# Tokens stage of an attention-and-experts kernel: two low parts on GpSimd, transposing form for two turns, loops written out

## The chip, the cores and the metric

The kernel runs on one core of a Trainium2 chip. The metric is the device time of one execution in microseconds (us).

## The reference, cut to what matters

For x of 4 x 2048 tokens with 256 features, the result is x + attention(xn) + experts(xn), with xn the layer-normalised x, everything in float32:

```python
x = L0_attn_x
xn = _layernorm(x, axis=-1)
x = x + _L0_attn_ref(xn, ...) + _L0_ffn_ref(xn, ...)

# attention: 16 heads of 16, softmax over 0.5 * dot + 0.5 * helical
q = x @ Wq.T + bq; k = x @ Wk.T + bk; v = x @ Wv.T + bv
q_hel = einsum('bshd,hed->bshe', qh, Whel) + bhel    # k_hel alike, both normalised in pairs
attn = softmax(alpha * dot + (1.0 - alpha) * helical, axis=-1)

# experts: one shared and eight routed, the best two of eight by sqrt(softplus(logits))
shared = silu(X @ sW1 + sb1) @ sW2 + sb2
activation = sqrt(softplus(logits))
top_vals, top_idx = top_k(activation, 2)
hdn = silu(einsum('nd,edh->enh', Xf, rW1) + rb1)
y = einsum('enh,ehd->end', hdn, rW2) + rb2
routed = einsum('ne,end->nd', combine, y)
```

## The kernel before, in words

There are three stages one after another: `tokens` (layer norm, projections, router, experts), `attention` (64 heads, one after another) and `project` (output projection and sum). Each has a block in which every engine runs its own instruction list, tied together by semaphores.

**Tokens.** 16 tiles of 512 tokens, in 4 batches of 4 tiles. Batches 0 and 3 are written out and batches 1 and 2 are one hardware loop (`Fori(1, B - 1)`) on each of the five engines. Products are made nearly exact with operands split in two: a rounded high part and a low part that is the rest; three of the four products are computed (high x high, low x high, high x low).

In one tile TensorE, in this order: projects Q (`project_qk(0)`, `(1)`), projects V and router logits for four groups of 128 tokens (line 351, into two PSUM banks in turn; the third group waits until VectorE has taken the first, `vr_out`), projects K (`project_qk(2)`, `(3)`), then runs the second layer of the experts of the *previous* tile (lines 367 to 380), with `turn_gate` of this tile (line 358, the gates transposed as a product with the identity) before its last quarter, and then the first layer of this tile's nine experts (line 351), with the transposes of the next tile's normalised x (line 341) behind expert 4.

ScalarE applies silu to each expert's output (`silu`, line 287, into `hid`, a ring of six slots; so output n waits until the low part of output n-6 is made, `hid_lo_ready`) and rounds it to its high part (`round_hid`, line 294). It also rounds q, k and x (`round_qk`, `round_xt`) and copies the turned gates out of PSUM (`copy_gate_t`, line 281).

SyncE issues the DMAs of a tile in a fixed order: the stores of q and k parts and of V (lines 191, 195), the store of the gates to `GS` (line 200), and after it has landed two loads that broadcast them to all partitions (`gate_b`, line 203), the store of `y`, and the load of x.

VectorE's order is written out by hand in its `batch` (from line 539 on): take V and logits of four groups (`take_vr`, lines 478 and 480), the router's steps, with the last three low parts of the previous tile between them (`low_hid`, line 504), low parts of q and k, ranks and gates (lines 583 to 591), statistics and normalising of the next tile, `take_y`, the low part of output 0; then, once the broadcast gates have landed: `weigh_hid` (line 500) of outputs 1 to 3, `low_xt` (line 466), and for e = 4 to 8 in turn `weigh_hid(e)` and `low_hid(e - 3)`.

GpSimd has little to do: a square root by `pow` for the router (line 243) and the reciprocal root of the variance (lines 233 and 235). `hid_lo` has one slot for each of nine outputs and no second set; the second layer of a tile reads it in the next tile.

**Attention.** For each head TensorE makes scores (line 920), ScalarE their exponentials (line 859), TensorE weighs V (line 932). Once per head a row of maxima is turned by a product with the identity (`turn_maxima`, line 981).

Of the kernel before, what the change touches and what calls it, by code (L numbers as in the profile page):

```python
# [7 lines left out]
F32 = mybir.dt.float32  # L8
# [9 lines left out]
NX = NE + 1  # L18
# [33 lines left out]
def tokens(nc, a):  # L52

    with ExitStack() as ctx:
# [57 lines left out]
            sem("mean_ready"), sem("rstd_ready"), sem("xn_ready"), sem("xt_ready"), sem("xt_hi_ready"), sem("xt_lo_ready"))  # L112
        const_ready, vr_ready, vr_out, qk_ready, qk_hi_ready, qk_lo_ready = (
            sem("const_ready"), sem("vr_ready"), sem("vr_out"), sem("qk_ready"), sem("qk_hi_ready"), sem("qk_lo_ready"))
        hidden_ready, silu_done, gated, hid_hi_ready, hid_lo_ready, y_mm, y_ready = (
            sem("hidden_ready"), sem("silu_done"), sem("gated"), sem("hid_hi_ready"), sem("hid_lo_ready"), sem("y_mm"), sem("y_ready"))
        router_step, exp_ready, log_ready, soft_ready, active_ready, gate_ready, gate_t_ready, gate_t_out = (
            sem("router_step"), sem("exp_ready"), sem("log_ready"), sem("soft_ready"), sem("active_ready"),
            sem("gate_ready"), sem("gate_t_ready"), sem("gate_t_out"))
# [10 lines left out]
        ROUTER_STEPS = 9  # L130
        LATE_IN = 5 * 16
        LATE_LOWS = 3
        QK_OUT = 8 * 16
        T = B * TILES

        with nc.Block() as block:

            @block.sync
            def _(sp):
# [68 lines left out]
                            store_y(t - 1)  # L208

                batch(0, True, False)  # L210
                with sp.Fori(1, B - 1) as b:
                    batch(b, False, False)
                batch(B - 1, False, True)
                store_y(T - 1)
# [5 lines left out]
            @block.gpsimd  # L220
            def _(pool):
                pool.memset(powers[:, 0, :], -0.5)
                pool.memset(powers[:, 1, :], 0.5)
                pool.memset(eps[:, :], LN_EPS)
                pool.memset(gate[:, :, :], 1.0)
                pool.memset(gate_s[:, :].bitcast(F32), 0.0)
                pool.memset(a["b2_split"][:, :].bitcast(F32), 0.0).then_inc(const_ready, 1)
                pool.wait_ge(const_ready, 1)

                def rstd_of(t, j):  # L230

                    pool.wait_ge(mean_ready, t + 1)
                    pool.tensor_tensor(mean_var[:, j % 2, :, 1], mean_var[:, j % 2, :, 1], eps[:, :], ALU.add).then_inc(ln_step, 1)
                    pool.wait_ge(ln_step, t + 1)
                    pool.tensor_tensor(rstd[:, j % 2, :], mean_var[:, j % 2, :, 1], powers[:, 0, 0:SUB], ALU.pow).then_inc(rstd_ready, 1)

                rstd_of(0, 0)

                def batch(b, last):
                    for j in range(TILES):  # L240
                        t = b * TILES + j
                        pool.wait_ge(soft_ready, t + 1)
                        pool.tensor_tensor(active[:, :, :].rearrange("p s e -> p (s e)"), softplus[:, :, :].rearrange("p s e -> p (s e)"),
                                           powers[:, 1, :], ALU.pow).then_inc(active_ready, 1)
                        if not (last and j == TILES - 1):
                            rstd_of(t + 1, j + 1)

                batch(0, False)
                with pool.Fori(1, B - 1) as b:
                    batch(b, False)  # L250
                batch(B - 1, True)

            @block.scalar
            def _(act):
                def round_xt(t, j):
                    act.wait_ge(xt_ready, t + 1)
                    act.activation(xt_hi[:, j % 2].rearrange("p c t -> p (c t)"), ps_t.rearrange("p c t -> p (c t)"),
                                   ACT.Copy).then_inc(xt_hi_ready, 1)

                def round_w(part):  # L260
                    lo, hi = W_PARTS[part]
                    act.wait_ge(w_in[part], 16)
                    for c in range(EC):
                        last = act.activation(a["w_hi"][:, c, lo:hi], w_raw[:, c, lo:hi], ACT.Copy)
                    last.then_inc(w_hi_ready, 1)

                round_w(0)
                round_xt(0, 0)
                round_w(1)
                act.wait_ge(bias_in, 32)  # L270

                def round_qk(t, m):
                    act.wait_ge(qk_ready, t * 4 + m + 1)
                    if m == 0:
                        wait(act, qk_out, t * QK_OUT)
                    act.activation(qk_hi[:, m, :], ps_qk[m], ACT.Identity, bias=a["bqk_sb"][:, m:m + 1]).then_inc(qk_hi_ready, 1)

                def copy_gate_t(t):
                    act.wait_ge(gate_t_ready, t + 1)
                    wait(act, gate_out, t * 16)  # L280
                    act.activation(gate_t[:, :], ps_v[0:NE, 0, :], ACT.Copy).then_inc(gate_t_out, 1)

                def silu(t, j, e):
                    act.wait_ge(hidden_ready, t * NX + e + 1)
                    if not isinstance(t, int) or t * NX + e >= RING:
                        act.wait_ge(hid_lo_ready, t * NX + e + 1 - RING)
                    act.activation(hid[:, (j * NX + e) % RING, :], ps_a[:, e % 2, :], ACT.Silu, bias=a["b1_sb"][:, e:e + 1]).then_inc(silu_done, 1)  # L287

                def round_hid(t, j, e):
                    if e == 0:  # L290
                        act.wait_ge(silu_done, t * NX + 1)
                    else:
                        act.wait_ge(gated, t * NE + e)
                    act.activation(hid_hi[:, e, :], hid[:, (j * NX + e) % RING, :], ACT.Copy).then_inc(hid_hi_ready, 1)

                def batch(b, first, last):
                    for j in range(TILES):
                        t = b * TILES + j
                        round_qk(t, 0)
                        round_qk(t, 1)  # L300
                        act.preload_act_table_set(LN_SET)
                        act.wait_ge(router_step, t * ROUTER_STEPS + 1)
                        act.activation(ex[:, :, :], absl[:, :, :], ACT.Exp, scale=-1.0).then_inc(exp_ready, 1)
                        act.wait_ge(router_step, t * ROUTER_STEPS + 2)
                        act.activation(logs[:, :, :], one_ex[:, :, :], ACT.Ln).then_inc(log_ready, 1)
                        round_qk(t, 2)
                        round_qk(t, 3)
                        act.preload_act_table_set(SILU_SET)
                        if not (first and j == 0):
                            copy_gate_t(t)  # L310
                        if first and j == 0:
                            act.wait_ge(late_in, LATE_IN)
                        silu(t, j, 0)
                        round_hid(t, j, 0)
                        for e in range(1, 5):
                            silu(t, j, e)
                        if first and j == 0:
                            copy_gate_t(t)
                        if not (last and j == TILES - 1):
                            round_xt(t + 1, j + 1)  # L320
                        for e in range(5, NX):
                            silu(t, j, e)
                            round_hid(t, j, e - 4)
                        for e in range(5, NX):
                            round_hid(t, j, e)

                batch(0, True, False)
                with act.Fori(1, B - 1) as b:
                    batch(b, False, False)
                batch(B - 1, False, True)  # L330

            @block.tensor
            def _(pe):
# [20 lines left out]
                def turn_gate(t):  # L354
                    pe.wait_ge(gate_ready, t + 1)
                    pe.wait_ge(vr_out, (t + 1) * SUB)
                    for s in range(SUB):
                        mm = pe.matmul(ps_v[:, 0, s * P:(s + 1) * P], gate[:, s, :], a["ident_sb"][:, :], start=True, stop=True)
                    mm.then_inc(gate_t_ready, 1)

                def bias(t, s):
# [8 lines left out]
                def second_layer(t, s):  # L370

                    out = ps_y[:, s // 2, (s % 2) * E:(s % 2 + 1) * E]
                    for e in range(NX):
# [2 lines left out]
                        pe.matmul(out, hid_hi[:, e, s * P:(s + 1) * P], w2_hi[:, e, :], start=False, stop=False)  # L376
                        pe.matmul(out, hid_hi[:, e, s * P:(s + 1) * P], w2_lo[:, e, :], start=False, stop=False)  # L377
                        if s == 0:
                            pe.wait_ge(hid_lo_ready, t * NX + e + 1)
                        mm = pe.matmul(out, hid_lo[:, e, s * P:(s + 1) * P], w2_hi[:, e, :], start=False, stop=(e == NX - 1))  # L380
                    if s % 2:
                        mm.then_inc(y_mm, 1)
# [51 lines left out]
                                    transpose_x(t + 1)  # L434

                batch(0, True, False)
                with pe.Fori(1, B - 1) as b:
                    batch(b, False, False)
                batch(B - 1, False, True)
                for s in range(SUB):  # L440
# [4 lines left out]
            def _(dve):  # L445
# [93 lines left out]
                def batch(b, first, last):  # L539
                    for j in range(TILES):  # L540
# [76 lines left out]
                            low_xt(t + 1, j + 1)  # L617
                        for e in range(4, NX):
                            weigh_hid(t, j, e)
                            low_hid(t, j, e - 3)  # L620

                batch(0, True, False)
                with dve.Fori(1, B - 1) as b:
                    batch(b, False, False)
                batch(B - 1, False, True)
                for e in range(NX - LATE_LOWS, NX):
# [30 lines left out]
def attention(nc, a, every_key):  # L657

    run = "again_" if every_key else ""
    with ExitStack() as ctx:  # L660
# [68 lines left out]
        with nc.Block() as block:  # L729
# [181 lines left out]
            def _(pe):  # L911
# [65 lines left out]
                def turn_maxima(h, helicals):  # L977

                    pe.wait_ge(best_ready, h + 1)
                    pe.wait_ge(hel_out, helicals)  # L980
                    pe.matmul(ps_h[0:TB, 0:P], best[:, :], a["ident_sb"][:, :], start=True, stop=True).then_inc(shift_ready, 1)  # L981

                for e in range(NHEL):
                    helical(0, e, 0, 1, first_banks[e])
# [395 lines left out]
```

## Time and profile before

| | us |
|---|---|
| median of three runs | 3795.6 (3795.21 to 3795.62) |
| the profiled execution, its own time | 3792.73 |
| its span, first to last instruction | 3790.6 |
| TensorE busy in it | 3687.7 (97%) |
| VectorE busy in it | 2840.3 (75%) |
| ScalarE busy in it | 2590.3 (68%) |
| GpSimd busy in it | 115.7 (3%) |
| mean granted clock of TensorE | 0.989 of full speed |

The share of an engine is its busy time over the span, over all stages together. The tokens stage takes about 640 us, attention 3020 to 3070 us with its first head, the projection 75 us. Records of TensorE's matmuls are pipelined, so they overlap; the pitch from start to start tells what one costs.

### The profile page before, as it was taken

To read this page: it belongs to the slowest core of one execution; us is meant where nothing else is said; L and a number is where in the kernel's file an instruction comes from. 1 tells how busy PE (TensorE), PEld (TensorE's weight loads), DVE (VectorE), ACT (ScalarE), POOL (GpSimd) and SP (SyncE) were. 2 spreads that over 40 slices of the span, in tenths; PEclk is the share of its full clock that TensorE was granted. 3 is DMA by queue.
4 is the path that set the end of the run, shared out by engine and by line. 5 is a ranking of instruction groups with operands and counts; after the bars stand their busy time and mean duration, and the time that the engine had idled before them with its cause. 6 is when DMAs were issued, how large, how long until landed. Compare 5 with 4: busy or idle time off the path is not lost. (4 is left out here: it accounts for less than half of the span.)

```text
span 3790.6 us, 62221 instructions
## 1 busy us (share of the span) xinstructions
PE 3687.7 (97%) x21474; PEld 2650.2 (70%) x21474; DVE 2840.3 (75%) x3875; ACT 2590.3 (68%) x2796; POOL 115.7 (3%) x62
## 2 busy tenths in 40 slices
PE   7999997899999999999999999999999999999997
PEld 6888886566666666666666666666666666666665
DVE  6766665777777777777777777777777777777753
ACT  4454544677777777777777777777777777777770
POOL 1212120000000000000000000000000000000000
PEclk9999998899999999999999999999999999999999
DMA  7654544655555555555555555555555555555556
GB/s 216 199 159 142 165 142 123 122 112 111 111 111 111 111 111 111 111 111 111 111 111 111 111 111 111 111 111 111 111 111 111 111 111 111 111 111 111 111 125 213
DMA packets 291774, 467.33 MB, mean 123 GB/s; under 512 B 66700, under 2 KB 157354, under 8 KB 281322
## 3 DMA queue, kind: packets, MB, share of 16 engines
q1 hardware_dynamic: 283242, 457.85, 52.4%
q10 hardware_dynamic: 8448, 8.39, 0.7%
q8 instruction: 49, 0.80, 0.1%
q14 instruction: 35, 0.29, 0.0%
HBM read 180.63 MB, written 83.10 MB: 70 GB/s over the span
## 5 line engine op out<-in xcount | busy, mean ns | idle before, releaser
L859 ACT ACTIVATE sb_probs<-ps_attention 128x1024 f32<-128x1024 f32 x2048 | 1970.5, 1028 | 710.4 <-PE ps_attention L920 640.7
L920 PE MATMUL ps_attention<-sb_qa,sb_ka 128*128 128x512 f32 x4096 | 1301.7, 399 | 5.3 <-issue 5.3
L920 PE MATMUL ps_attention<-sb_qb,sb_kb 114*128 114x512 f32 x4096 | 1288.6, 396 | 0.0
L920 PEld LDWEIGHTS ps_attention<-sb_qa,sb_ka 128*128 128x128 f32 x4096 | 766.9, 190 | 280.9 <-issue 112.3
L932 PE MATMUL ps_attention<-sb_probs,sb_v_ones 128*32 128x512 f32 x8192 | 916.2, 593 | 0.0
L920 PEld LDWEIGHTS ps_attention<-sb_qb,sb_kb 114*128 114x128 f32 x4096 | 775.8, 189 | 180.3
L932 PEld LDWEIGHTS ps_attention<-sb_probs,sb_v_ones 128*32 128x32 f32 x8192 | 355.0, 110 | 454.4 <-issue 252.9
L1040 DVE COPY sb_q_own<-ps_attention 128x512 f32<-128x512 f32 x128 | 88.1, 688 | 172.5 <-PE ps_attention L952 172.5
L1147 DVE RECIPROCAL sb_o_sum<-sb_o_sum 128x512 f32<-128x512 f32 x64 | 214.6, 3353 | 2.2
L287 ACT ACTIVATE sb_hid<-ps_tokens,sb_b_sb 128x512 f32<-128x512 f32 x144 | 99.3, 689 | 130.1 <-PE ps_tokens L351 105.1
L351 PE MATMUL ps_tokens<-sb_xt_hi,sb_w_hi 128*128 128x512 f32 x416 | 167.7, 403 | 8.6 <-issue 3.5
L351 PE MATMUL ps_tokens<-sb_xt_lo,sb_w_hi 128*128 128x512 f32 x416 | 165.7, 398 | 0.0
L351 PE MATMUL ps_tokens<-sb_xt_hi,sb_w_lo 128*128 128x512 f32 x416 | 165.7, 398 | 0.0
L380 PE MATMUL ps_tokens<-sb_w_hi,sb_hid_lo 128*128 128x256 f32 x576 | 163.5, 284 | 1.8 <-DVE sb_hid_lo L504 1.8
L376 PE MATMUL ps_tokens<-sb_w_hi,sb_hid_hi 128*128 128x256 f32 x576 | 164.1, 285 | 0.0
L377 PE MATMUL ps_tokens<-sb_w_lo,sb_hid_hi 128*128 128x256 f32 x576 | 163.3, 284 | 0.0
L1112 DVE TENSOR_SCALAR sb_shift_hi<-ps_attention 16x128 fp32r<-16x128 f32 x64 | 17.8, 279 | 183.9 <-PE ps_attention L981 183.9
L1100 DVE TENSOR_REDUCE sb_row_max<-ps_attention 128x4 f32<-128x512 f32 (+1 forms) x192 | 154.5, 861 | 0.0
L1040 DVE COPY sb_q_mate<-ps_attention 128x512 f32<-128x512 f32 x128 | 88.5, 692 | 83.8 <-PE ps_attention L952 83.8
L1134 DVE COPY sb_o_sb<-ps_attention 128x512 f32<-128x512 f32 x64 | 44.3, 692 | 141.5 <-PE ps_attention L932 141.5
L500 DVE TENSOR_TENSOR sb_hid<-sb_hid,sb_gate_b 128x512 f32<-128x512 f32 x128 | 85.1, 687 | 84.0 <-DMA sb_gate_b<-GS 84.0
L952 PE MATMUL ps_attention<-sb_q_src,sb_hel_w 112*128 112x512 f32 x256 | 103.5, 407 | 25.3 <-DMA sb_q_src<-QS 12.5
(160 smaller groups left out, 4248.8 us busy)
## 6 DMA issues: line engine op xcount, KB each, us to landing
sb_ka<-sb_k_high SPq DMA_DIRECT2D x256, 256.0 KB, 4.4
sb_gate_b<-GS SPq DMA_DIRECT2D x32, 1024.0 KB, 6.4
sb_qa<-sb_q_high SPq DMA_DIRECT2D x128, 256.0 KB, 3.8
sb_qb<-sb_q_high SPq DMA_DIRECT2D x128, 256.0 KB, 4.6
sb_qa<-sb_q_low SPq DMA_DIRECT2D x128, 256.0 KB, 5.2
sb_kb<-sb_k_low SPq DMA_DIRECT2D x128, 256.0 KB, 5.4
sb_q_src<-QS SPq DMA_DIRECT2D x128, 128.0 KB, 5.5
sb_k_src<-KS SPq DMA_DIRECT2D x128, 128.0 KB, 2.5
```

Source lines behind the costliest of these rows:

```text
L287: act.activation(hid[:, (j * NX + e) % RING, :], ps_a[:, e % 2, :], ACT.Silu, bias=a["b1_sb"][:, e:e + 1]).then_inc(silu_done, 1)
L351: mm = pe.matmul(out, lhs[l](c), rhs[r](c), start=(k == 0), stop=(k == len(terms) - 1))
L376: pe.matmul(out, hid_hi[:, e, s * P:(s + 1) * P], w2_hi[:, e, :], start=False, stop=False)
L377: pe.matmul(out, hid_hi[:, e, s * P:(s + 1) * P], w2_lo[:, e, :], start=False, stop=False)
L380: mm = pe.matmul(out, hid_lo[:, e, s * P:(s + 1) * P], w2_hi[:, e, :], start=False, stop=(e == NX - 1))
L859: act.activation(probs[:, tb % GROUP, half * HALF:(half + 1) * HALF], ps_s[:, BUF[k], :], ACT.Exp, scale=0.125).then_inc(exp_done, 1)
L920: mm = pe.matmul(ps_s[:, BUF[k], c * 512:(c + 1) * 512], rows[K][s][0:depth, tb * P:(tb + 1) * P], rows[Q][s][0:depth, at:at + 512], start ...
L932: mm = pe.matmul(ps_o[32 * c:32 * c + 32, :], v_ones[:, s, V_SLOT[tb], :], probs[:, tb % GROUP, c * 512:(c + 1) * 512], start=(tb == 0), s ...
L952: pe.matmul(ps_h if out is None else out, hel_w[:, mine, :], src[:, chunk * 512:(chunk + 1) * 512], start=True, stop=True).then_inc(hel_re ...
L1040: dve.tensor_copy(dst[:, :].rearrange("p (q i) -> p q i", q=2)[:, :, chunk * 256:(chunk + 1) * 256], bank.rearrange("p (i q) -> p q i", q= ...
L1100: dve.tensor_reduce(row_max[:, 0, :].rearrange("p (q r) -> p r q", q=2)[:, blk:blk + blks, :], bank.rearrange("p (r q t) -> p r q t", q=2, ...
L1147: dve.reciprocal(o_sum[:, :], o_sum[:, :]).then_inc(o_step, 1)
```

## The change

- In the tokens stage the low parts of outputs 2 and 4 (`POOL_LOWS`) of every tile are made by GpSimd instead of VectorE, behind its other two jobs of the tile, after a wait on the previous tile's second layer (`y_mm`, since `hid_lo` has one set) and on the rounding (`hid_hi_ready`). They have a semaphore of their own, `pool_lo_ready`, and `low_done` picks the right one for ScalarE's silu and TensorE's second layer.
- `turn_gate` and `turn_maxima` use `pe.transpose` instead of a matmul with the identity.
- The hardware loop over batches 1 and 2 is a Python loop on all five engines, so the code of four batches is straight.

```diff
+        POOL_LOWS = (2, 4)
+        OWN_LOWS = [e for e in range(NX) if e not in POOL_LOWS]
+
+        def low_done(eng, t, e):
+            if e in POOL_LOWS:
+                eng.wait_ge(pool_lo_ready, t * len(POOL_LOWS) + POOL_LOWS.index(e) + 1)
+            else:
+                eng.wait_ge(hid_lo_ready, t * len(OWN_LOWS) + OWN_LOWS.index(e) + 1)
+
...
-                with sp.Fori(1, B - 1) as b:
+                for b in range(1, B - 1):
                     batch(b, False, False)
...
                         if not (last and j == TILES - 1):
                             rstd_of(t + 1, j + 1)
+                        wait(pool, y_mm, 2 * t)
+                        for e in POOL_LOWS:
+                            pool.wait_ge(hid_hi_ready, t * NX + e + 1)
+                            pool.tensor_tensor(hid_lo[:, e, :], hid[:, (j * NX + e) % RING, :], hid_hi[:, e, :].bitcast(F32),
+                                               ALU.subtract).then_inc(pool_lo_ready, 1)
...
                     act.wait_ge(hidden_ready, t * NX + e + 1)
-                    if not isinstance(t, int) or t * NX + e >= RING:
-                        act.wait_ge(hid_lo_ready, t * NX + e + 1 - RING)
+                    if t * NX + e >= RING:
+                        low_done(act, (t * NX + e - RING) // NX, (t * NX + e - RING) % NX)
...
-                        mm = pe.matmul(ps_v[:, 0, s * P:(s + 1) * P], gate[:, s, :], a["ident_sb"][:, :], start=True, stop=True)
+                        mm = pe.transpose(ps_v[:, 0, s * P:(s + 1) * P], gate[:, s, :], a["ident_sb"][:, :])
...
                         if s == 0:
-                            pe.wait_ge(hid_lo_ready, t * NX + e + 1)
+                            low_done(pe, t, e)
...
                             weigh_hid(t, j, e)
-                            low_hid(t, j, e - 3)
+                            if e - 3 not in POOL_LOWS:
+                                low_hid(t, j, e - 3)
...
-                    pe.matmul(ps_h[0:TB, 0:P], best[:, :], a["ident_sb"][:, :], start=True, stop=True).then_inc(shift_ready, 1)
+                    pe.transpose(ps_h[0:TB, 0:P], best[:, :], a["ident_sb"][:, :]).then_inc(shift_ready, 1)
```

## Rows read from the trace of the kernel before

**Rows 1.** The page: span, busy time of each engine.
```profile
span 3790.6 us, 62221 instructions
...
PE 3687.7 (97%) x21474; PEld 2650.2 (70%) x21474; DVE 2840.3 (75%) x3875; ACT 2590.3 (68%) x2796; POOL 115.7 (3%) x62
```

**Rows 2.** Windows: the attention loop; length, busy us and count by engine, clock, DMA.
```profile
690.00:3714.00 3024.00, 3016.71 (x17498) 2056.97 (x17496) 2355.36 (x2770) 2276.41 (x2327) 0.00 (x0) 1.00 0.52 111
```

**Rows 3.** TensorE's waits, whole run: total us, times, longest.
```profile
PE ps_tokens L351 <- DVE sb_logit L480: 13.5, 14, 2.1
```

**Rows 4.** TensorE's timeline in tile 9: start, us, instruction, idle before and releaser.
```profile
397.47 0.28 PE L351 MATMUL ps_tokens<-sb_w_lo,sb_xt_hi 128*128 128x264 f32 x1
399.09 0.39 PE L351 MATMUL ps_tokens<-sb_w_hi,sb_xt_hi 128*128 128x264 f32 x1 [1.34 <-DVE sb_logit L480]
```

**Rows 5.** VectorE's timeline in the same tile.
```profile
389.50 1.90 DVE L500 TENSOR_TENSOR sb_hid<-sb_hid,sb_gate_b 128x512 f32<-128x512 f32 x3 [5.76 <-DMA sb_gate_b<-GS]
...
392.44 0.68 DVE L500 TENSOR_TENSOR sb_hid<-sb_hid,sb_gate_b 128x512 f32<-128x512 f32 x1
...
397.94 0.69 DVE L504 TENSOR_TENSOR sb_hid_lo<-sb_hid,sb_hid_hi 128x512 fp32r<-128x512 f32 x1
...
398.88 0.16 DVE L480 TENSOR_TENSOR sb_logit<-ps_tokens,sb_bvr_sb 128x8 f32<-128x8 f32 x1
```

**Rows 6.** ScalarE's timeline in the same tile.
```profile
391.37 0.62 ACT L294 ACTIVATE sb_hid_hi<-sb_hid 128x512 fp32r<-128x512 f32 x1
393.82 0.69 ACT L287 ACTIVATE sb_hid<-ps_tokens,sb_b_sb 128x512 f32<-128x512 f32 x1 [1.83 <-DVE sb_hid_lo L504]
```

**Rows 7.** Timeline of the gates in tile 9: ScalarE's copy, then SyncE's queue.
```profile
377.05 0.59 ACT L281 ACTIVATE sb_gate_t<-ps_tokens 8x512 f32<-8x512 f32 x1 [9.19 <-PE ps_tokens L358]
...
379.48 1.22 SPq L200 DMA_DIRECT2D GS<-sb_gate_t  x1
384.48 0.80 SPq L203 DMA_DIRECT2D sb_gate_b<-GS  x2
```

**Rows 8.** Lines 358, 341, 981: ns min/median/max, first and last start; then timeline.
```profile
L358 PE MATMUL ps_tokens<-sb_ident,sb_gate x128: 270/275/377, 35.0 to 600.8; 128*128 128x128 f32 x128
...
L341 PE MATMUL ps_tokens<-sb_ident,sb_xn x128: 271/273/476, 10.1 to 574.9; 128*128 128x128 f32 x128
...
L981 PE MATMUL ps_attention<-sb_ident,sb_best x128: 272/282/421, 662.3 to 3655.3; 128*16 128x128 f32 x128
...
375.88 1.05 PE L358 MATMUL ps_tokens<-sb_ident,sb_gate 128*128 128x128 f32 x8
...
1151.34 0.28 PE L981 MATMUL ps_attention<-sb_ident,sb_best 128*16 128x128 f32 x1
...
1198.60 0.28 PE L981 MATMUL ps_attention<-sb_ident,sb_best 128*16 128x128 f32 x1
```

**Rows 9.** TensorE's timeline between the loop's two turns.
```profile
318.16 0.47 PE L351 MATMUL ps_tokens<-sb_xt_hi,sb_w_hi 128*128 128x512 f32 x1 [3.50 <-issue]
```

**Rows 10.** Windows after two holes of TensorE (the first behind its 2.1 us hole).
```profile
244.30:247.70 3.40, 3.40 (x15) 3.21 (x15) 1.33 (x8) 1.84 (x3) 0.00 (x0) 0.51 0.30 63
...
319.40:322.80 3.40, 3.40 (x11) 2.74 (x10) 0.38 (x1) 1.33 (x3) 0.00 (x0) 0.51 0.08 14
...
399.00:402.40 3.40, 3.31 (x20) 3.01 (x21) 2.41 (x10) 2.36 (x4) 0.00 (x0) 1.00 0.23 41
```

**Rows 11.** GpSimd: its memset, its 4-column power, that power and VectorE's work in time.
```profile
L225 POOL MEMSET sb_gate<- x1: 524/524/524, 0.9 to 0.9; 128x512 f32 x1
...
L235 POOL TENSOR_TENSOR sb_rstd<-sb_mean_var,sb_powers x16: 1007/1007/2052, 7.5 to 565.7; 128x4 f32<-128x4 f32 x16
...
37.34 2.05 POOL L235 TENSOR_TENSOR sb_rstd<-sb_mean_var,sb_powers 128x4 f32<-128x4 f32 x1
...
37.24 1.28 DVE L527 SCALAR_TENSOR_TENSOR sb_hel<-sb_xn,sb_low_row,sb_hel 112x1024 fp32r<-112x1024 f32 x1
...
29.48 2.56 DVE L519 TENSOR_TENSOR sb_w_lo<-sb_gate_b,sb_w_hi 128x2304 fp32r<-128x2304 f32 x1
```

More of the change, by code:

```diff
@@ L114, in tokens @@
             sem("const_ready"), sem("vr_ready"), sem("vr_out"), sem("qk_ready"), sem("qk_hi_ready"), sem("qk_lo_ready"))
-        hidden_ready, silu_done, gated, hid_hi_ready, hid_lo_ready, y_mm, y_ready = (
-            sem("hidden_ready"), sem("silu_done"), sem("gated"), sem("hid_hi_ready"), sem("hid_lo_ready"), sem("y_mm"), sem("y_ready"))
+        hidden_ready, silu_done, gated, hid_hi_ready, hid_lo_ready, pool_lo_ready, y_mm, y_ready = (
+            sem("hidden_ready"), sem("silu_done"), sem("gated"), sem("hid_hi_ready"), sem("hid_lo_ready"), sem("pool_lo_ready"), sem("y_mm"), sem("y_ready"))
         router_step, exp_ready, log_ready, soft_ready, active_ready, gate_ready, gate_t_ready, gate_t_out = (
@@ L246, in batch @@
                             rstd_of(t + 1, j + 1)
+                        wait(pool, y_mm, 2 * t)
[3 more added lines that the diff above has]
+                                               ALU.subtract).then_inc(pool_lo_ready, 1)
                 batch(0, False)
-                with pool.Fori(1, B - 1) as b:
+                for b in range(1, B - 1):
                     batch(b, False)
@@ L327, in _ @@
                 batch(0, True, False)
-                with act.Fori(1, B - 1) as b:
+                for b in range(1, B - 1):
                     batch(b, False, False)
@@ L436, in _ @@
                 batch(0, True, False)
-                with pe.Fori(1, B - 1) as b:
+                for b in range(1, B - 1):
                     batch(b, False, False)
@@ L619, in batch @@
                             weigh_hid(t, j, e)
-                            low_hid(t, j, e - 3)
+                            if e - 3 not in POOL_LOWS:
+                                low_hid(t, j, e - 3)
                 batch(0, True, False)
-                with dve.Fori(1, B - 1) as b:
+                for b in range(1, B - 1):
                     batch(b, False, False)
```

## The prediction

> **What bounds the kernel now.** I read the page first: TensorE is busy for 97% of a span of 3790.6 us [rows 1]. I then cut the span by stages: attention, 690 to 3714 us, has TensorE busy for 3016.7 of 3024 us and GpSimd not at all [rows 2]. Two heads at the same point of that loop lie 47.26 us apart [rows 8], and this pitch does not change over the trace, so a head is exactly as long as TensorE's own work in it. The tokens stage (0 to 640 us, 16 tiles of about 37 us) is nearly full too, but with one regular hole: the table of waits has 14 stops, 13.5 us together and 2.1 us at the longest, of a line 351 matmul for VectorE's `sb_logit` [rows 3]. That is 0.96 us a tile.
>
> Rows 4 show such a hole (tile 9): after 397.47 us the third value projection starts only at 399.09, because its PSUM bank is free once VectorE has taken the first one. VectorE is late because of what lies ahead of it: it waits 5.76 us for the broadcast gates, starts at 389.50, weighs three outputs, makes `xt_lo`, then alternates weighing and low parts at the pitch of 0.60 us that the first three show (1.90 us for three of 0.69) until the low part at 397.94; the take of V and logits follows, ending at 399.04 [rows 5]. From the landing of the gates to that end it is 9.5 us, and it is 9.45 to 9.54 in 12 of the 14 tiles that have the hole (in the other two the second half of the gates landed late). The gates come by a chain that SyncE sets: `gate_t` ends at 377.64, but the store is issued at 379.48, behind the key stores of SyncE's queue, and the reload at 384.48 [rows 7].
>
> So in this stage the period of a tile is a chain (take of the last V, router, SyncE's queue, gates, VectorE's sequence, take of the first V), and TensorE's own work is 0.96 us shorter than it.
>
> **The change, part by part.**
>
> 1. *Maxima by transposing.* Line 981 has 128 records for 64 calls: a float32 product is issued as two passes. Line 341, already the transposing form, has 128 records for 128 calls, one pass, of the same length (273 against 275 ns) [rows 8]. Eight passes take 1.05 us with 0.275 us for one, so the pitch is (1.05-0.275)/7 = 0.11 us. One pass less in each of 64 heads, on an engine that never waits: 64 x 0.11 = **-7.0 us**. The bounds are 0 (if a change of mode costs a pass) and -7.
>
> 2. *Gates by transposing.* Four passes less a tile, 0.44 us of TensorE. But SyncE reaches the store 1.8 us after `gate_t` is done [rows 7], so earlier gates do not make the chain shorter. The 0.44 us only widen the hole to 1.40 us, as long as the chain is the longer one. Worth 0 in a tile with a hole left, 0.44 in one without (7.0 us over 16).
>
> 3. *Two low parts to GpSimd.* VectorE's sequence behind the gates loses two slots of 0.60 us. Not all of it comes back: ScalarE's silu of output 7 waits for the low part of output 1 (its slot in the ring of six), from the end of its previous rounding at 391.99 to 393.82, and roundings and low parts follow it [rows 6]. Laying the remaining instructions out by these durations, the last low part starts at 396.94 instead of 397.94, with the slots of 6 and 8 now waiting for ScalarE: I get 1.0 us less for the chain, the pure gain if GpSimd disturbs nobody.
> GpSimd's own price: no row has such an operation. Its memset of the same size, one stream, took 524 ns [rows 11]; a subtraction has three streams, so 0.52 to 1.57 us, and I take 1.05. The Trainium skill (GPSIMD Engine Reference, Performance versus the Vector engine) gives about twice VectorE's time for two inputs, which would be an estimate of 1.2 us.
> Do they meet? GpSimd's 4-column power takes 1007 ns in the median, but 2052 once: the one that started at 37.34 us beside a VectorE operation with two inputs in SBUF, 37.24 to 38.52 [rows 11]. It waited for that one to end. The other way round, VectorE's large subtraction at 29.48 ran while a power was computed, and took 2.56 us for 2304 columns, 1.1 ns a column, less than the 1.3 ns of the small ones [rows 5, 11]. The Trainium skill (SBUF — State Buffer, Who interferes with whom) calls it an exclusive lock: a VectorE instruction with two SBUF inputs and a GpSimd one that reads SBUF exclude each other, and whoever comes second is fully blocked; the first row agrees, the second does not show it.
> Low part 2 is free to start when its rounding ends at 391.99 [rows 6], while VectorE makes `xt_lo`, which reads PSUM and one SBUF input. It starts near 392.1 and ends near 393.15; the weighing due at 392.44 [rows 5] then starts 0.7 us late. Low part 4 comes while VectorE runs without a pause, and as at 37.34 us it would be GpSimd that waits, until VectorE takes V from PSUM. The chain then is 1.0-0.7 = **0.3 us shorter**, in 14 tiles **-4.2 us**. Nobody waits for low part 4 soon: its matmul is in the next tile's second layer. Behind the lows on GpSimd stands only the next tile's power; the wait on `y_mm` ahead of them is met long before. Silu 8 waits for low part 2, done 3 us ahead of it.
>
> 4. *Loop written out.* TensorE stands still for 3.50 us at 318.16, the one jump back of the loop [rows 9]; batches 0 and 3 are straight code already and show no such stop. Right behind it the clock is granted at 0.51, 1.2 GHz, as it is after the 2.1 us hole (244.3 to 247.7), and not after the 1.34 us one [rows 4, 10]. Such a stretch of 3.4 us does the work of 1.7. Without the jump the tile has the usual hole, 0.96+0.44-0.3 = 1.1 us, and no fall of the clock: -3.5-0.44+1.1-1.7 = **-4.5 us**. It can't be less than nothing unless straight code has stops of its own; then they cost 3.5 us each.
>
> 5. *Ends.* First and last tile and the ramp of attention: each at most the same terms once, **-0.8 us**.
>
> Sum: -7.0-4.2-4.5-0.8 = -16.5 us on the profiled execution, 3792.7 us (span 3790.6 and 2.1 around it). The median of the runs shown, 3795.6, is 2.9 above it, so the forecast is **3779 us**.
>
> **The rivals.**
>
> *A, no contention.* If VectorE and GpSimd run side by side unhindered, as the subtraction at 29.48 us did, the chain loses 1.0 us a tile: -14.0, the hole shrinks to 0.4, the jump gives -3.5-0.44+0.4-1.7 = -5.2, the clock's fall after the long hole goes too (-1.3), ends -1.5, attention -7.0: -29, **3767 us**. Against it is the power of 2052 ns.
>
> *C, the lock goes round in turn.* If low part 4 also gets in between two VectorE operations, the last low part waits for it: +1.05 us, and with low part 2's 0.7 the chain is 0.75 us longer than before. The hole would be 0.96+0.44+0.75 = 2.15 us. The point that decides lies here: behind 2.1 us the clock fell, behind 1.34 it didn't, and a fall just after the hole lies on the first part of the chain (the takes of V run at half speed, +1.4 us). So: 14 x (0.75+1.4) = +30, the jump -2, attention -7: +21, **3817 us**, slower. For it: the hole is already near that point, and VectorE's operations are back to back. If the chain grows by 0.3 us only, no fall comes and it is +4.2-4.0-7 = -7, 3789 us. The skill's rule, taken strictly, is this case whenever GpSimd comes first both times.
>
> *D, the transposing form gives nothing*, because it doesn't do what line 341 shows in a mix with 32-column weights, or ScalarE's exponentials set the head. ScalarE's share of 68% of the span and the constant 47.26 us speak against it. Then -9.5: 3786 us.
>
> **How the numbers follow.** Forecast (part of the lock) 0.38, A 0.32, C with falling clock 0.15, C without 0.08, D 0.07. What a measurement of this kernel can tell from no change is about 0.2%, 7.6 us. The forecast, A and D lie below 3788 (0.77); C without the fall lies about on it and is counted with no change, most of it; C with the fall is slower. Faster 0.79, same 0.08, slower 0.13. The range goes from A with holes that close altogether (14 x 1.4 us instead of 14, -34: 3762) to C just short of its point (0.6 us more in the chain, 3793) with four falls of the clock (3799); beyond it lies C, 0.15, and little else.
>
> **What would show it.** Right: line 358 with 64 records and line 981 with 64; head pitch 47.15 us; no stop for "issue" near 318 us; GpSimd's subtraction near 1 us for low part 2; the weighing of output 4 starting or ending late beside it, low part 4 finishing only beside the takes of V; the hole for `sb_logit` still there in most tiles at 1.1 us. A shows as holes under 0.5 us and VectorE's operations at their old 0.69 us. C shows as VectorE operations of 1.5 us and more twice a tile, holes above 2 us and a granted clock near 0.5 behind them. A head pitch of 47.26 us would refute part 1; a stop of TensorE inside the first layer for silu 8 would mean that ScalarE waits for GpSimd, which I costed at nothing.

## The result and the profile after

The changed kernel takes 3801.2 us in the median of 20 runs, against 3794.1 us of 20 runs of the kernel before: a ratio of 1.0018, 95% interval 1.0012 to 1.0025. It is slower by 7 us where I forecast some 16 us less. The runs spread by some 10 us for either kernel, so the profiled execution (span 3803.5 us) lies at the upper end of its own.

The page after, span and busy time [rows 1 before]:

```profile
span 3803.5 us, 61285 instructions
...
PE 3686.7 (97%) x21346; PEld 2554.1 (67%) x21346; DVE 2852.6 (75%) x3843; ACT 2589.3 (68%) x2796; POOL 158.8 (4%) x94
```

TensorE has 128 records fewer, 64 for each of the two turns, as the change says. VectorE has 32 instructions fewer and is *busier* by 12 us: that is the first sign. TensorE's waits, whole run (total, times, longest), the line that answers to [rows 3]:

```profile
PE ps_tokens L365 <- DVE sb_logit L494: 31.4, 15, 2.5
```

The holes went from 13.5 to 31.4 us. No wait for "issue" is left in the tokens stage, so the 3.50 us stop of [rows 9] is gone. Now VectorE's sequence in tile 9 of the changed kernel, which answers to [rows 5], and GpSimd's timeline beside it:

```profile
400.41 0.69 DVE L514 TENSOR_TENSOR sb_hid<-sb_hid,sb_gate_b 128x512 f32<-128x512 f32 x1 [6.05 <-DMA sb_gate_b<-GS]
...
402.22 1.22 DVE L480 TENSOR_TENSOR sb_xt_lo<-ps_tokens,sb_xt_hi 128x1024 fp32r<-128x1024 f32 x1
403.36 1.49 DVE L514 TENSOR_TENSOR sb_hid<-sb_hid,sb_gate_b 128x512 f32<-128x512 f32 x1
...
406.78 0.69 DVE L518 TENSOR_TENSOR sb_hid_lo<-sb_hid,sb_hid_hi 128x512 fp32r<-128x512 f32 x1
407.39 2.37 DVE L514 TENSOR_TENSOR sb_hid<-sb_hid,sb_gate_b 128x512 f32<-128x512 f32 x2
409.68 0.68 DVE L518 TENSOR_TENSOR sb_hid_lo<-sb_hid,sb_hid_hi 128x512 fp32r<-128x512 f32 x1
...
410.62 0.15 DVE L494 TENSOR_TENSOR sb_logit<-ps_tokens,sb_bvr_sb 128x8 f32<-128x8 f32 x1
```

```profile
403.01 1.29 POOL L259 TENSOR_TENSOR sb_hid_lo<-sb_hid,sb_hid_hi 128x512 fp32r<-128x512 f32 x1 [13.36 <-ACT sb_hid_hi L308]
407.93 1.28 POOL L259 TENSOR_TENSOR sb_hid_lo<-sb_hid,sb_hid_hi 128x512 fp32r<-128x512 f32 x1 [3.63 <-ACT sb_hid_hi L308]
```

The weighing of output 4 took 1.49 us instead of 0.69, and ends 0.55 us after GpSimd does; of the two weighings in the merged row at 407.39 the second took 1.76 us. So each of GpSimd's two operations held up one of VectorE's here. Of the chain behind the gates 10.36 us are left in this tile (400.41 to 410.77), against 9.54 before, although two slots of 0.60 us were taken out. Who waits for GpSimd's result does not matter much: between 50 and 620 us TensorE never stood still for it, and ScalarE's silu did once, for 0.5 us.

To see where a tile's time went I cut it at three events in each trace: the end of the first take of V, the end of the last one, the start of the first weighing. Means over 14 tiles, in us, worked out from VectorE's records:

| | period of a tile | takes of V | last take to gates | gates to first take |
|---|---|---|---|---|
| before | 37.75 | 2.40 | 25.34 | 10.02 |
| changed kernel | 38.90 | 2.67 | 25.78 | 10.46 |
| e1, no low part on GpSimd | 37.55 | 2.38 | 25.60 | 9.57 |
| e3, GpSimd reading beside | 39.71 | 2.79 | 25.69 | 11.23 |
| e4, GpSimd writing beside | 37.54 | 2.44 | 25.54 | 9.57 |
| e6, low part 8 | 36.78 | 2.31 | 24.94 | 9.52 |
| e7, low parts 7 and 8 | 36.45 | 2.31 | 24.64 | 9.51 |
| e10, low part 4 | 37.04 | 2.41 | 25.60 | 9.04 |

(The mean of before holds the tile with the loop's jump, 14.45 us, and two in which the second half of the gates landed late, 11.01 and 10.73; the 11 others have 9.45 to 9.54.) Against e1 the changed kernel loses 1.35 us a tile: 0.89 behind the gates, 0.18 ahead of them, 0.29 in the takes of V, which run at the lower clock after some of the longer holes. Granted clock in four windows, the column before the last two numbers; the first and the last begin behind holes of 2.53 and 2.51 us:

```profile
371.80:375.20 3.40, 3.40 (x14) 2.94 (x13) 2.28 (x9) 1.65 (x3) 0.00 (x0) 0.50 0.35 84
410.90:414.30 3.40, 3.40 (x21) 3.05 (x22) 2.37 (x10) 2.33 (x5) 0.00 (x0) 1.00 0.28 59
604.00:607.30 3.30, 3.30 (x11) 2.74 (x11) 2.60 (x10) 1.26 (x3) 0.00 (x0) 0.50 0.34 79
526.30:529.70 3.40, 3.40 (x21) 3.05 (x22) 2.39 (x10) 2.35 (x6) 0.00 (x0) 1.00 0.29 66
```

The clock fell to 1.2 GHz in eight stretches of the tokens stage between 50 and 620 us, against two before.

Attention: two turns of the maxima, one head apart, in TensorE's timeline:

```profile
1168.91 0.28 PE L996 MATMUL ps_attention<-sb_ident,sb_best 128*16 128x128 f32 x1
...
1216.10 0.28 PE L996 MATMUL ps_attention<-sb_ident,sb_best 128*16 128x128 f32 x1
```

A head takes 47.19 us, 0.067 less than before [rows 8].

### The profile page after: what moved, and what is told of

It reads as the page before. It is cut to its first block and busy times, and to the rows that moved or that the text cites. A ratio compares the mean times of both kernels' runs of the same rounds, so it can differ in the third digit from the quotient of the medians.

```text
span 3803.5 us, 61285 instructions
## 1 busy us (share of the span) xinstructions
PE 3686.7 (97%) x21346; PEld 2554.1 (67%) x21346; DVE 2852.6 (75%) x3843; ACT 2589.3 (68%) x2796; POOL 158.8 (4%) x94
## 5 line engine op out<-in xcount | busy, mean ns | idle before, releaser
L947 PE MATMUL ps_attention<-sb_probs,sb_v_ones 128*32 128x512 f32 x8192 | 905.4, 594 | 0.0
L947 PEld LDWEIGHTS ps_attention<-sb_probs,sb_v_ones 128*32 128x32 f32 x8192 | 253.1, 110 | 567.4 <-issue 519.8
L514 DVE TENSOR_TENSOR sb_hid<-sb_hid,sb_gate_b 128x512 f32<-128x512 f32 x128 | 111.9, 915 | 86.3 <-DMA sb_gate_b<-GS 75.7
```

The source lines that it names most:

```text
L514: dve.tensor_tensor(slot, slot, gate_b[:, e - 1, :], ALU.mult).then_inc(gated, 1)
L947: mm = pe.matmul(ps_o[32 * c:32 * c + 32, :], v_ones[:, s, V_SLOT[tb], :], probs[:, tb % GROUP, c * 512:(c + 1) * 512], start=(tb == 0), s ...
```

## The experiments

Ratios are to the kernel before, with their 95% intervals, from 5 to 11 runs of each kernel. Theory L is a lock between VectorE and GpSimd; the rivals are named where they come up.

**e1, no low part on GpSimd** (both turns transposed, loops written out):

```diff
-        POOL_LOWS = (2, 4)
+        POOL_LOWS = ()
```

> The change without GpSimd's low parts (POOL_LOWS empty, so VectorE makes all nine). Theory L (a lock between VectorE and GpSimd lengthens the chain of a tile): from the gates' landing to the first take of V 9.46 us again instead of 10.4, holes of 0.96 + 0.44 = 1.4 us, clock falls rarer than the eight of the changed kernel; attention -4.4 us (0.07 a head), the jump of the loop about -4: 9 us under before, ratio 0.9976, so 16 us under the changed kernel. Rival S (straight code or the transposing form of the gates costs in the tokens stage, and GpSimd does not): the chain stays above 10 us, ratio 1.001 to 1.002.

Measured: 0.9966 (0.9954 to 0.9978), 3783.3 us. The chain behind the gates was 9.45 to 9.47 us again in 12 of 15 tiles, and one fall of the clock was left from 50 to 620 us. So all of the loss, 1.0018 against 0.9966 or 20 us, comes with GpSimd's two operations, and rival S falls.

**e2, the loops alone:**

```diff
-                with pe.Fori(1, B - 1) as b:
+                for b in range(1, B - 1):
```

(the same on the other four engines)

> Before, with the loops written out and nothing else. Theory L: the 3.5 us stop at 318 us and the clock's fall behind it go, a hole of 0.9 us comes in their place: -4 us, ratio 0.9989; attention pitch 47.26 us. Rival S: straight code has stops of its own or slower waits, ratio 1.000 or above, with waits for issue in the tokens stage.

Measured: 0.9977 (0.9967 to 0.9987), about -9 us. Across the former jump, from first take to first take, tiles 7 to 8 went from 41.58 to 37.08 us, which is the 4.5 us that I had worked out. Nothing else in the trace points to the loops: the kernel before has two tiles whose second half of the gates landed late (11.0 and 10.7 us behind the gates), but e1 has one such tile too. The interval begins at -5 us.

**e3, GpSimd reads beside VectorE.** e1, and GpSimd subtracts scratch data at the moments of low parts 2 and 4; nothing waits for it, and VectorE makes all nine low parts:

```diff
-                        for e in POOL_LOWS:
+                        for k, e in enumerate((2, 4)):
+                            wait(pool, pool_lo_ready, 2 * t + k)
                             pool.wait_ge(hid_hi_ready, t * NX + e + 1)
-                            pool.tensor_tensor(hid_lo[:, e, :], hid[:, (j * NX + e) % RING, :], hid_hi[:, e, :].bitcast(F32),
+                            pool.tensor_tensor(w_raw[:, 0, 0:TOK], w_raw[:, 0, TOK:2 * TOK], w_raw[:, 1, TOK:2 * TOK],
                                                ALU.subtract).then_inc(pool_lo_ready, 1)
```

> As e1 (VectorE makes all lows), but GpSimd does two subtractions of 128x512 on scratch data at the moments of lows 2 and 4 (nothing waits for them). Theory L: they meet VectorE's two-input operations and block them as in the changed kernel, and VectorE has lost no work: chain 9.46 + 0.8 to 1.9 = 10.3 to 11.4 us, ratio to before 1.003 to 1.009, VectorE means of weighing over 0.85 us. Rival R (the loss comes from who waits for GpSimd's result, silu or the second layer): same as e1, 0.9976.

**e4, GpSimd writes beside VectorE.** As e3, with a write and no read:

```diff
-                            pool.tensor_tensor(w_raw[:, 0, 0:TOK], w_raw[:, 0, TOK:2 * TOK], w_raw[:, 1, TOK:2 * TOK],
-                                               ALU.subtract).then_inc(pool_lo_ready, 1)
+                            pool.memset(w_raw[:, 0, 0:1280], 0.0).then_inc(pool_lo_ready, 1)
```

> As e3, but GpSimd does two memsets of 128x1280 (about 1.3 us each) at the same moments: it writes SBUF and reads nothing. Theory L in the form that only the second read path is shared: VectorE's weighing stays 0.69 us, chain 9.46, ratio as e1, 0.9976. If the writes exclude each other too: as e3.

Measured: e3 1.0065 (1.0052 to 1.0079), e4 0.9963 (0.995 to 0.9977). VectorE and then GpSimd in tile 1 of e3:

```profile
90.07 0.69 DVE L519 TENSOR_TENSOR sb_hid_lo<-sb_hid,sb_hid_hi 128x512 fp32r<-128x512 f32 x1
90.68 1.78 DVE L515 TENSOR_TENSOR sb_hid<-sb_hid,sb_gate_b 128x512 f32<-128x512 f32 x1
...
94.19 0.68 DVE L515 TENSOR_TENSOR sb_hid<-sb_hid,sb_gate_b 128x512 f32<-128x512 f32 x1
94.79 1.77 DVE L519 TENSOR_TENSOR sb_hid_lo<-sb_hid,sb_hid_hi 128x512 fp32r<-128x512 f32 x1
```

```profile
90.16 1.75 POOL L260 TENSOR_TENSOR sb_w_raw<-sb_w_raw 128x512 f32<-128x512 f32 x1 [13.07 <-ACT sb_hid_hi L309]
94.50 1.51 POOL L260 TENSOR_TENSOR sb_w_raw<-sb_w_raw 128x512 f32<-128x512 f32 x1 [2.60 <-ACT sb_hid_hi L309]
```

One operation waits for the other: the first of VectorE's ends at 90.76, GpSimd's 1.15 us later at 91.91, and VectorE's next, begun at 90.68, ends 0.55 us after that. In e4 VectorE's weighings were (min/median/max ns, by line) untouched beside memsets of 1.17 us:

```profile
L514 DVE TENSOR_TENSOR sb_hid<-sb_hid,sb_gate_b x128: 679/684/694, 47.8 to 617.8; 128x512 f32<-128x512 f32 x128
```

```profile
L260 POOL MEMSET sb_w_raw<- x32: 1165/1169/1176, 50.3 to 616.9; 128x1280 f32 x32
```

In e3 GpSimd held up VectorE in 28 of 32 cases; in the other four GpSimd waited and VectorE was untouched. So, with the takes of V in e6 below, it is reads that exclude each other, and rival R (who waits for GpSimd's result) falls: in e3 nobody does. The Trainium skill (SBUF — State Buffer, Who interferes with whom) has it so: a VectorE instruction with two SBUF inputs contends with a GpSimd one that reads SBUF, not with one that only writes. Both halves are shown here, 1.78 us against 0.69.

**e5, low part 2 only** (`POOL_LOWS = (2,)`):

> The change with POOL_LOWS = (2,): VectorE makes low part 4 again. Theory L: only the weighing of output 4 is blocked (about 1.5 us instead of 0.69), and one slot of 0.6 is saved, so the chain from the gates' landing to the first take of V is 9.7 us, between the 9.46 without and the 10.4 with both; ratio 0.997 to 0.998. If instead every low part on GpSimd costs the same: 9.9 us, 0.999.

Measured: 0.999 (0.9981 to 0.9999); 10.04 us behind the gates. In all 16 tiles one VectorE operation took over 1.1 us. My 9.7 us was too little: I had let low part 2 start 0.4 us ahead of the weighing of output 4, but in 14 tiles it came anywhere from 0.4 us ahead to 0.3 us behind its start, and the later it came, the longer it held up that operation or the next one, by 0.7 to 1.1 us. In the last two tiles it came during low part 1 and held up a later weighing by 0.5 to 0.6 us.

**e6, low part 8 only.** VectorE makes it between the router's steps of the next tile; GpSimd can make it while VectorE takes V from PSUM:

```diff
-        POOL_LOWS = (2, 4)
+        POOL_LOWS = (8,)
...
-                        if not (first and j == 0):
+                        if not (first and j == 0) and NX - 1 not in POOL_LOWS:
                             low_hid(t - 1, j - 1, NX - 1)
```

(and so for outputs 6 and 7 and the last tile)

> The change with POOL_LOWS = (8,): GpSimd makes the last low part of a tile, which VectorE makes between the router's steps of the next one, ahead of the low parts of q. Theory L: GpSimd's 1.3 us now lie beside VectorE's takes of V, which read PSUM and one SBUF input, so nothing is blocked; the chain from the last take of V to the gates' landing loses one slot of 0.6 us (25.3 to 24.7 us), the one behind it stays 9.46: 14 x 0.6 = 8 us under e1, ratio 0.994 to 0.995. Rival T (takes of V are blocked too, any VectorE operation with an SBUF input is): takes of 1 us and more, ratio as e1 or above.

**e7, low parts 7 and 8** (`POOL_LOWS = (7, 8)`):

> The change with POOL_LOWS = (7, 8). Theory L: low part 7 is ready while VectorE still makes low part 5, so one of them blocks the other for up to 1.3 us, against a second slot of 0.6 saved in the router: ratio 0.994 to 0.999, chain behind the gates 9.5 to 10.8 us. Rival T: 1.000 or above.

Measured: e6 0.9944 (0.9931 to 0.9958), e7 0.9933 (0.992 to 0.9947), 3770.3 us, with e12 below (3770.4) the fastest kernel of the study. In e6, GpSimd and VectorE in tile 9:

```profile
386.87 1.29 POOL L259 TENSOR_TENSOR sb_hid_lo<-sb_hid,sb_hid_hi 128x512 fp32r<-128x512 f32 x1 [18.13 <-ACT sb_hid_hi L308]
```

```profile
386.58 0.42 DVE L492 TENSOR_TENSOR sb_v<-ps_tokens,sb_bvr_sb 128x256 f32<-128x256 f32 x1
386.91 0.16 DVE L494 TENSOR_TENSOR sb_logit<-ps_tokens,sb_bvr_sb 128x8 f32<-128x8 f32 x1
387.01 0.42 DVE L492 TENSOR_TENSOR sb_v<-ps_tokens,sb_bvr_sb 128x256 f32<-128x256 f32 x1
```

The takes, which read one SBUF input beside PSUM, keep their 0.42 us under GpSimd's 1.29. The part ahead of the gates went from 25.60 (e1) to 24.94 us, one slot. Rival T falls. In e7 the other low part, 7, did meet a two-input operation, VectorE's low part 5, in tile 9:

```profile
385.18 0.69 DVE L518 TENSOR_TENSOR sb_hid_lo<-sb_hid,sb_hid_hi 128x512 fp32r<-128x512 f32 x1
```

```profile
385.26 2.99 POOL L259 TENSOR_TENSOR sb_hid_lo<-sb_hid,sb_hid_hi 128x512 fp32r<-128x512 f32 x2 [19.91 <-ACT sb_hid_hi L308]
```

Here it was GpSimd that waited (1.75 us for low part 7, the first of the two), and no VectorE operation between the gates and the take of V was held up in any tile. So low part 8 had a neighbour that it can't hold up, and low part 7 met one that it could have held up, but didn't.

**e9, low parts 6, 7 and 8**, and **e10, low part 4 only**, were to tell who goes first:

> The change with POOL_LOWS = (6, 7, 8). Theory L with the order of asking: low 6 is released by its rounding about 0.5 us before VectorE comes to low part 5, so GpSimd asks first, as low part 4 did in the changed kernel, and low part 5 is blocked until its end: 10.5 to 10.8 us from the gates' landing to the first take of V, against one more slot of up to 0.6 us saved ahead: 0.5 to 1 us a tile worse than e7, ratio 0.996 to 0.998. Rival V (VectorE always goes first, as low part 5 did in e7): chain 9.46, ratio 0.993 or lower.

> The change with POOL_LOWS = (4,). Theory L: the rounding of output 4 ends while VectorE weighs output 7, GpSimd asks before the weighing of output 8 does, and that one is blocked for 1.2 us against one slot of 0.6 saved: 10.1 us, ratio 0.999 to 1.000. Rival V: 9.0 us, 0.993.

Measured: e9 0.994 (0.9926 to 0.9953), e10 0.9951 (0.9937 to 0.9965). My rule, that who asks first goes first, falls. e10, VectorE and GpSimd in tile 9:

```profile
389.54 1.28 DVE L514 TENSOR_TENSOR sb_hid<-sb_hid,sb_gate_b 128x512 f32<-128x512 f32 x2
390.75 0.68 DVE L518 TENSOR_TENSOR sb_hid_lo<-sb_hid,sb_hid_hi 128x512 fp32r<-128x512 f32 x1
391.35 0.41 DVE L492 TENSOR_TENSOR sb_v<-ps_tokens,sb_bvr_sb 128x256 f32<-128x256 f32 x1
```

```profile
389.86 2.71 POOL L259 TENSOR_TENSOR sb_hid_lo<-sb_hid,sb_hid_hi 128x512 fp32r<-128x512 f32 x1 [16.47 <-ACT sb_hid_hi L308]
```

GpSimd begins during the first of three VectorE operations that follow each other without a pause, none is held up, and it ends at 392.57, 1.14 us after the third. There the chain behind the gates is 8.85 us, one slot less than 9.46. But in three of 15 tiles it is 10.1 to 10.3 and VectorE was held up, though in two of them GpSimd began at the same phase. One of the two:

```profile
130.09 2.38 DVE L514 TENSOR_TENSOR sb_hid<-sb_hid,sb_gate_b 128x512 f32<-128x512 f32 x2
```

```profile
130.42 1.51 POOL L259 TENSOR_TENSOR sb_hid_lo<-sb_hid,sb_hid_hi 128x512 fp32r<-128x512 f32 x1 [16.46 <-ACT sb_hid_hi L308]
```

In e9 VectorE went first at low part 5 in every tile (9.49 us behind the gates), so that half of rival V holds. A third slot moved brought nothing more: e9's interval overlaps e7's, and in the traces a tile takes 36.72 us against 36.45. GpSimd's third operation reached into the router, whose first step reads the logits twice, and there GpSimd was first: the step, 0.19 us in e7, took 0.91 to 0.96 us in 15 of 16 tiles of e9, as here:

```profile
352.42 0.95 DVE L569 SCALAR_TENSOR_TENSOR sb_absl<-sb_logit 128x32 f32<-128x32 f32 x1
```

**e8, the maxima alone** (line 981 as `pe.transpose`, all else as before):

> Before with the transposing form of the maxima alone. Theory: pitch of a head 47.19 us instead of 47.26, 64 x 0.07 = -4.3 us, ratio 0.9989, tokens stage as before (stop at 318 us included). Rival: the form changes nothing by itself and the 0.07 us belong to another edit: pitch 47.26, ratio 1.000.

Measured: 0.9988 (0.9979 to 0.9997), every head 47.19 us, -4.3 us by 64 x 0.067. Its trace, with the loop still in it, has the stop at the jump too, but longer than the 3.50 us of [rows 9]:

```profile
320.94 0.76 PE L351 MATMUL ps_tokens<-sb_xt_hi,sb_w_hi 128*128 128x512 f32 x1 [5.48 <-issue]
```

Its tile took 44.78 us, where that of the kernel before took 41.58.

**e11 and e12, the gates turned by the product again**, in e1 and in e7:

```diff
-                        mm = pe.transpose(ps_v[:, 0, s * P:(s + 1) * P], gate[:, s, :], a["ident_sb"][:, :])
+                        mm = pe.matmul(ps_v[:, 0, s * P:(s + 1) * P], gate[:, s, :], a["ident_sb"][:, :], start=True, stop=True)
```

> e1 with the gates turned by the product of before. Theory H (TensorE's 0.44 us lie in a hole): holes 0.44 us shorter, same time as e1, 0.9966 (within 0.001). Rival: TensorE's time counts, 16 x 0.44 = 7 us more, 0.9984.

> e7 with the gates turned by the product of before. In e7 seven of 15 tiles have no hole, there 0.44 us now count: 3 to 4 us more than e7, ratio 0.9941. Rival: nothing, 0.9933.

Measured: e11 0.997 (0.9958 to 0.9982), e12 0.9939 (0.9925 to 0.9952). TensorE's waits for VectorE in e1 and in e11:

```profile
PE ps_tokens L365 <- DVE sb_logit L494: 20.5, 15, 2.9
```

```profile
PE ps_tokens L365 <- DVE sb_logit L494: 14.4, 15, 1.6
```

The holes are 1.37 us with the transposing form and 0.96 with the product, 0.41 apart, as four passes of 0.11 would make, and the times agree within their intervals, with the rival's 0.9984 just outside e11's: the saved passes lie in the hole. e12 can't be told from e7, nor from the 3 to 4 us that I expected, so what the form is worth once the holes are gone stays open.

## Why the prediction was wrong

**What bounds the kernel: right.** In the tokens stage a tile is as long as its chain over the gates and VectorE, in attention as TensorE's work. e1, e6 and e11 behave by that.

**Part 1, maxima: the mechanism right, the size off.** I took 0.11 us a head from the pitch of passes of 128 columns; with 16-column weights between the passes it is 0.067. Term -7.0, measured -4.3.

**Part 2, gates: right** that they are worth nothing while a hole is left (e11 against e1), and near in its price, that the hole widens by 0.44 (0.41 measured).

**Part 3 is the step that failed.** "Low part 4 comes while VectorE runs without a pause, and as at 37.34 us it would be GpSimd that waits". One row with VectorE first was read as a rule of precedence. In the changed kernel it was the other way round: each of GpSimd's 32 operations held up one of VectorE's, and 32 of these lie above 1.1 us. Low part 2 was priced about right, 0.7 us against 0.73 to 1.1; the hold by low part 4, which the sum had at nothing, is 1.07 to 1.1 us. With them the prediction's own working comes out for tile 9: 9.46 - 1.0 + 0.80 + 1.07 = 10.33 us, and 10.36 is measured. e10 shows the other branch, in which GpSimd waits: there the chain is one slot shorter, as the prediction would have it. So the step was wrong on who waits. The term was -4.2; e1 against the changed kernel makes it about +20 us.

Three more points lie under that step. GpSimd's time, taken as 1.05 us, is 1.28 to 1.29 where nothing blocks it and 1.14 from VectorE's release to its end; the prediction's other estimate, 1.2, lay nearer. The rule that the prediction cites from the Trainium skill (SBUF — State Buffer, Who interferes with whom) was in the text with the right case, C, and a chance of 0.15 for its form with falls of the clock. That the two exclude each other is borne out by e3. That whoever comes second is blocked is not always so: in e10 VectorE operations that start 0.28 and 0.88 us after GpSimd's still went first. And the subtraction at 29.48 us, used for case A, met no subtraction of GpSimd but a power, in the timeline of the kernel before:

```profile
25.44 5.43 POOL L243 TENSOR_TENSOR sb_active<-sb_softplus,sb_powers 128x32 f32<-128x32 f32 x1 [16.88 <-DVE sb_softplus L570]
```

This power ended at 30.87, so it lay beside only the first 1.4 us of the subtraction, and it takes 5.43 us for 32 columns, where GpSimd's subtraction takes 1.29 for 512: no row for two operations that both read 512 columns.

**Rival C happened, with its price too high**: +21 forecast, +7 measured. The chain behind the gates grew by 0.8 to 1.2 us over the 9.46 of before, against C's 0.75; holes are 31.4/15 = 2.1 us, as C has it. But the clock fell in eight tiles of 15, not in all, and the takes of V lost 0.29 us a tile in the mean, not 1.4. So GpSimd's two operations cost 20 us and not 30; the loops gave back 9 and not 2, the maxima 4 and not 7.

**Part 4, loops: mechanism right, size off.** The jump's tile gained 4.5 us as worked out; the measured gain is 9 (5 to 12.5). Part of the difference can be the stop itself, which has no fixed length: in e8 it is 5.48 us, and its tile takes 7.7 us more than e2's 37.08. These are two traces of one execution each; what makes up the rest, if anything does, is not shown.

The measured parts add up: 0.9977 (loops) x 0.9988 (maxima) = 0.9965, e1 0.9966; then 1.0018/0.9966 for GpSimd, +20 us.

## What to carry to other kernels

In these runs a subtraction handed from VectorE to GpSimd cost VectorE nothing beside instructions that read at most one operand from SBUF (e6). Beside two-input ones one of the two engines waits until the other is done, and it may be VectorE: 0.7 to 1.1 us in most cases, more than the 0.60 us slot that was saved. So choose which piece to hand over by what VectorE does at that moment, not by which engine has time: the same edit with outputs 7 and 8 instead of 2 and 4 turned +0.18% into -0.67%. Where the piece does meet a two-input operation, price both orders. And before pricing TensorE's savings, ask whether it waits in that stage: passes saved in front of a hole only widen it.

## What the runs showed of the hardware that I had not expected

Who goes first when GpSimd comes into an unbroken row of VectorE's two-input operations is not fixed by who began first. In e10 two VectorE operations went ahead of GpSimd's in 12 of 16 tiles, and in four VectorE was held up; 11 of the 12 and three of the four have GpSimd starting 0.32 to 0.33 us into a weighing. At low part 5 in e9 VectorE always went first; in e3 it did in 4 of 32 cases, in e5 and in the changed kernel in none (many of these operations of GpSimd began beside `low_xt`, which reads one operand from SBUF, and so were running when the weighing came). What decides was not found.

Nor does the length of a hole alone tell whether TensorE's clock falls. In the changed kernel eight of the 12 holes above 2 us were followed by a stretch at 1.2 GHz (2.53 us at 370.93 was, 2.51 us at 526.20 was not), and in e10 one below 2 us was:

```profile
576.61 0.47 PE L365 MATMUL ps_tokens<-sb_w_hi,sb_xt_hi 128*128 128x264 f32 x1 [1.81 <-DVE sb_logit L494]
...
576.70:580.10 3.40, 3.40 (x14) 3.27 (x15) 1.29 (x7) 1.95 (x3) 0.00 (x0) 0.51 0.28 62
```
